# Row sums of a softmax over 39 pair sums a head, added on GpSimd, in place of 77 exponentials

### What does this kernel compute?

```python
def _L0_xattn_ref(hidden_states, encoder_hidden_states, mask_A, mask_B, Wq, Wk, Wv, Wo, bo, ...):
    q = hidden_states @ Wq
    k = encoder_hidden_states @ Wk
    v = encoder_hidden_states @ Wv
    ...
    logits = jnp.einsum('bhqd,bhkd->bhqk', q, k) * scale
    ...
    logits = logits + col_bias[None, None, :, :]
    probs = jax.nn.softmax(logits, axis=-1)
    out = jnp.einsum('bhqk,bhkd->bhqd', probs, v)
    out = out.transpose(0, 2, 1, 3).reshape(B, HW, HEADS * HEAD_DIM)
    out = out @ Wo + bo
    out = out + residual
    return out
```

### Which lines change?

After the exponential of a tile, GpSimd adds keys 0 to 37 of each head to keys 38 to 75 and copies key 76 beside them, into a buffer `pairs` of 39 numbers a head; VectorE's row sum reads that buffer in place of `prob`. There is one such buffer: GpSimd fills it once VectorE has summed the tile before. In the schedule GpSimd's step stands behind the normalisation of the tile before. The setup's `bias_a` now lies in `pairs`.

```diff
@@ step_of
-    return steps + tile("sum", t + 2) + rest
+    return steps + tile("sum", t + 2) + tile("half", t + 3) + rest
@@ buffers
-        bias_a = sb("bias_a", [P, LAYERS, TPB, MARKED])
+
+        pairs = sb("pairs", [P, HEADS, KEYS // 2 + 1])
+        bias_a = pairs[:, 0:MARKED].rearrange("p h k -> p (h k)")[:, 0:LAYERS * TPB * MARKED].rearrange(
+            "p (l j m) -> p l j m", j=TPB, m=MARKED)
@@ VectorE
             def denominators(l, t):
                 n = l * TILES + t
-                dve.wait_ge(s_exp, n + 1)
-                nc.vector.tensor_reduce(tot[:, t % RING], by_head(prob[:, t % RING]), AX.X, ALU.add).then_inc(s_sum, 1)
+                dve.wait_ge(s_pairs, n + 1)
+                nc.vector.tensor_reduce(tot[:, t % RING], pairs[:], AX.X, ALU.add).then_inc(s_sum, 1)
                 dve.wait_ge(s_sum, n + 1)
                 nc.vector.reciprocal(rec[:, t % RING], tot[:, t % RING]).then_inc(s_rec, 1)
@@ GpSimd
+            def add_pairs(l, t):
+                n = l * TILES + t
+                pool.wait_ge(s_exp, n + 1)
+                if n >= 1:
+                    pool.wait_ge(s_sum, n)
+                else:
+                    pool.wait_ge(s_bias, 2)
+                of_head, half = by_head(prob[:, t % RING]), KEYS // 2
+                nc.gpsimd.tensor_tensor(pairs[:, :, 0:half], of_head[:, :, 0:half], of_head[:, :, half:2 * half], ALU.add)
+                nc.gpsimd.tensor_copy(pairs[:, :, half:], of_head[:, :, 2 * half:]).then_inc(s_pairs, 1)
...
-            run({"split": split_w, "scale": scale_w, "x": first_x, "residual": split_x, "sums": sums, "sum": normalise})
+            run({"split": split_w, "scale": scale_w, "x": first_x, "residual": split_x, "sums": sums, "half": add_pairs,
+                 "sum": normalise})
```

More of the change, by code:

```diff
@@ L305, in build @@
         s_scores, s_biased, s_max, s_shift = sem("s_scores"), sem("s_biased"), sem("s_max"), sem("s_shift")
+        s_pairs = sem("s_pairs")
         s_exp, s_sum, s_rec, s_prob = sem("s_exp"), sem("s_sum"), sem("s_rec"), sem("s_prob")
@@ L721, in marks @@
                 wide = [P, LAYERS, TPB, MARKED]
-                for side, to in ((0, bias_a), (1, bias)):
-                    last = nc.vector.tensor_tensor(to[:], side_bias[:, side].unsqueeze(1).unsqueeze(3).to_broadcast(wide),
+                for side, to in ((0, bias_a), (1, bias[:])):
+                    last = nc.vector.tensor_tensor(to, side_bias[:, side].unsqueeze(1).unsqueeze(3).to_broadcast(wide),
                                                    in_place[:, :, side].unsqueeze(2).to_broadcast(wide), ALU.mult)
@@ L726, in marks @@
                 dve.wait_ge(s_bias, 1)
-                nc.vector.tensor_tensor(bias[:], bias[:], bias_a[:], ALU.add).then_inc(s_bias, 1)
+                nc.vector.tensor_tensor(bias[:], bias[:], bias_a, ALU.add).then_inc(s_bias, 1)
             def split_w(l, piece):
```

### What did one profiled run look like?

How to read it: one execution, slowest core, us unless ns; L and a number is a source line. 1 busy time by engine, 2 the same in 40 slices (tenths; PEclk the granted TensorE clock), 3 DMA queues, 4 the chain that set the end, 5 groups by cost and what they waited for, 6 DMA issues and landing times.

```text
span 474.6 us, 6458 instructions
## 1 busy us (share of the span) xinstructions
PE 447.1 (94%) x2524; PEld 334.5 (70%) x2524; DVE 351.8 (74%) x408; ACT 276.2 (58%) x501; POOL 211.1 (44%) x125
## 2 busy tenths in 40 slices
PE   8888799999899999999999999999999999997986
PEld 4776587666567577876786668777677668886875
DVE  5669787979685775789866777788966768888821
ACT  3666675655557686566646676565654657544520
POOL 2373445643535464365524536355642433343430
PEclk9999999999999999999999999999999999999999
DMA  7322000001100100201110000010010000000001
GB/s 244 85 83 57 22 1 0 23 0 23 45 1 22 24 1 1 61 7 46 44 46 22 24 22 1 22 46 22 23 46 0 0 2 0 1 12 12 12 22 33
DMA packets 9238, 13.78 MB, mean 29 GB/s; under 512 B 991, under 2 KB 3500, under 8 KB 9209
## 3 DMA queue, kind: packets, MB, share of 16 engines
q1 hardware_dynamic: 9032, 12.99, 9.6%
q10 hardware_dynamic: 176, 0.39, 0.2%
HBM read 12.33 MB, written 1.05 MB: 28 GB/s over the span
## 4 chain that ended last, share of the span: by engine, by line
PE 72%; DVE 20%; ACT 6%; issue 1%; POOL 0%; DVEq 0%
PE ps L540 21%; PE ps L510 20%; PE ps L437 9%; PE ps L517 8%; DVE prob L775 5%; DVE mx L768 5%; PE ps L475 3%; DVE tot L782 3%; PE ps L484 3%; DVE m_lo L755 2%; PE ps L524 2%; PE ps L463 2%; ACT pT L628 2%; PE ps L425 1%; PE ps L386 1%
## 5 line engine op out<-in xcount | busy, mean ns | idle before, releaser
L850 POOL TENSOR_TENSOR prob<-prob,rec 128x1232 f32<-128x1232 f32 x64 | 144.1, 2252 | 162.5 <-DVE rec L784 162.5
L540 PE MATMUL ps<-pT,vw 128*128 128x512 f32 (+3 forms) x400 | 159.8, 515 | 1.9 <-DVE xT L789 1.9
L628 ACT COPY pT<-ps 128x512 f32<-128x512 f32 x128 | 68.6, 588 | 64.7 <-PE ps L517 64.6
L768 DVE TENSOR_REDUCE mx<-ps 128x16 f32<-128x1232 f32 x64 | 91.9, 1437 | 8.3 <-PE ps L510 6.6
L775 DVE TENSOR_TENSOR prob<-ps,mx 128x1232 f32<-128x1232 f32 x64 | 92.3, 1442 | 6.4
L510 PE MATMUL ps<-m_hi,xT_hi 128*128 128x512 f32 (+1 forms) x192 | 86.0, 448 | 10.6 <-DVE prob L775 8.6
L782 DVE TENSOR_REDUCE tot<-prob 128x16 f32<-128x1232 f32 x64 | 91.3, 1426 | 0.0
L540 PEld LDWEIGHTS ps<-pT,vw 128*128 128x128 f32 (+1 forms) x400 | 67.1, 190 | 25.0 <-issue 21.8
L820 POOL TENSOR_TENSOR w_lo<-w_sb,w_hi 128x512 fp32r<-128x512 f32 (+1 forms) x32 | 40.6, 1270 | 77.6 <-ACT w_hi L577 77.5
L643 ACT ACTIVATE prob<-prob 128x1232 f32<-128x1232 f32 x48 | 59.4, 1239 | 17.4 <-DVE prob L775 17.3
L510 PE MATMUL ps<-m_hi,xT_lo 128*128 128x512 f32 (+1 forms) x192 | 68.1, 355 | 0.0
(11 more groups left out here) (87 smaller groups left out, 511.7 us busy)
## 6 DMA issues: line engine op xcount, KB each, us to landing
w_sb<-in_w SPq DMA_DIRECT2D x40, 256.0 KB, 2.7
xT<-in_x SPq DMA_DIRECT2D x4, 256.0 KB, 5.7
out_x<-out_sb SPq DMA_DIRECT2D x8, 128.0 KB, 1.8
ctx_sb<-in_ctx ACTq DMA_DIRECT2D x1, 308.0 KB
w_sb<-in_w SPq DMA_DIRECT2D x2, 128.0 KB, 2.3
vectors_sb<-in_vectors SPq DMA_DIRECT2D x1, 134.0 KB, 3.2
pT<-in_ranks ACTq DMA_DIRECT2D x1, 70.1 KB
idx_sb<-in_idx SPq DMA_DIRECT2D x1, 4.8 KB
```

Of the source, the lines that this page charges most:

```text
L540: mm = nc.tensor.matmul(ps[:, OUT_BANK, 0:tiles * P], vw[0:rows, b, c], pT[0:rows, b % 2, c, j * P:(j + tiles) * P], start=(c == 0), stop= ...
L628: last = nc.scalar.copy(to[:, 4 * i:4 * i + 4], ps[:, bank + i].rearrange("p (c n) -> p c n", n=P))
L768: nc.vector.tensor_reduce(mx[:, t % RING], by_heads, AX.X, ALU.max).then_inc(s_max, 1)
L850: nc.gpsimd.tensor_tensor(by_head(prob[:, t % RING]), by_head(prob[:, t % RING]), rec[:, t % RING].unsqueeze(2).to_broadcast([P, HEADS, KE ...
```

### How long did it take before?

| | us |
|---|---|
| time, median of 3 runs | 476.82 (476.31 to 479.13) |
| the profiled execution's own time | 476.39 |
| its span in the trace | 474.6 |
| ScalarE busy | 276.2 |
| chain of waits, share of TensorE | 72% |
| chain of waits, share of VectorE | 20% |
| of it maximum L768 / subtraction L775 / row sum L782 | 5% / 5% / 3% |

### What did the forecast say?

TensorE was taken to bound most of the kernel, busy 447.1 of 474.6 us; 3 to 5 us gained from its waits on VectorE led to a forecast of 473.5 us, range 468 to 478 us.

### What happened to the run time?

About level: a run takes 0.48% more time than it did.

The changed kernel takes 480.37 us (median of 18 runs, 478.36 to 484.03), the kernel before on the same chip 478.99 us (18 runs, 476.10 to 481.70). The ratio is 1.0048, 95% interval 1.0025 to 1.0071: 2.3 us, or about half a per cent, slower. (The two medians differ by only 1.4 us, the two means by 2.3 us. Of the 18 runs of the kernel before 7 took under 477 us, of those of the changed kernel none.) The profiled execution took 479.28 us and its span is 477.5 us, 2.9 us over the span before.

What follows compares the result with a forecast made beforehand.

Steps and rivals of the forecast that it cites:

- a term put at nothing: Whole kernel: the forecast held no term for a change of TensorE's granted clock, so no time was set against it.
- VectorE's 43 us: Row sums of 64 tiles: shortened from 1.43 to about 0.75 us each, 43 us of VectorE's 351.8, mostly becoming idle time.
- TensorE's 8.6 us of waits for VectorE's shift: Before score products: TensorE's waits for VectorE's shift, from which, with smaller waits, 3 to 5 us were to be gained.
- some smaller waits on VectorE: TensorE's waits on other VectorE results, counted with the 8.6 us as source of the 3 to 5 us gain.
- The prices of the sum: Per tile: row sum about 0.75 us, GpSimd's pair add and copy about 1.8 us; GpSimd's busy total about 320 us.
- The loop over GpSimd: Per tile: sum, reciprocal, normalise, pair add and copy, together about 5.05 us, just inside the shortest tiles' 5.35 us.
- the rival: About 20 short tiles: GpSimd loop passes 5.6 us, VectorE waits 0.3 to 0.5 us; about 484 us; slower-by-over-1% chance 0.17.
- the slack: Last tile: its sum comes about 1 us later, with two tiles of slack before it is needed.
- GpSimd's own slack: GpSimd's busy time: 211.1 us were to become about 320, still under the span of 474.6 us.

### Why was the prediction wrong?

Forecast were 473.5 us, a gain of 3.3 us, by way of TensorE's waits for VectorE; measured is a loss of 0.48% (interval 0.25 to 0.71%), which is 2.3 us.

**The main cause of the slowdown is TensorE's clock.** In all 18 runs of the changed kernel the mean granted clock is 0.993 or less, while the kernel before has runs at 1.000 (13 of 57). In the profiled execution the clock falls twice to the 1.2 GHz level in the last 50 us, behind idle times of 2.38 and 2.27 us of TensorE, and costs 1.5 and 1.7 us. With dummy products in both idle times the changed kernel has runs at clock 1.000 again and they take 476.19 to 476.55 us, those of the kernel before, filled likewise, 476.19 to 476.58 us: the ratio to the kernel before went from 1.0048 to 1.0000 (0.9971 to 1.0029). Falls early in the kernel, which both kernels have in some runs, blur the medians (478.93 and 479.05 us filled); the runs without any fall do not have that. Apart from the clock, the change is worth next to nothing either way, and its time would have lain inside the range of 468 to 478 us. The step that failed first is therefore a term put at nothing: the prediction had none for the clock, whose row was 1.00 all through the one profiled execution of before; neither the spread of the three times (476.31 to 479.13 us) nor TensorE's idle time of 2.38 us at 430 us was read as a sign.

The first of the two falls came with no longer idle time at all. The same 2.38 us lay 1.28 us earlier, since the kernel had gained that much. With the kernel before moved the other way, by 2.15 us of dummy products ahead of that place, all of 11 runs had a fall in the clock, and the profiled one had it there.

The Trainium skill, in TensorE: Matmul & The Clock Gate, "What's actually happening", says that the chip judges TensorE's activity in a window that runs free and isn't started by the kernel. The traces agree in so far as one and the same idle time drew a fall at 431 us and none at 432 us. How far it is free of the kernel's own course they leave open: none of the 18 runs of the changed kernel was without a fall, against 13 of 57 of the kernel before.

**The size of the gain came out, its source did not.** The prediction said that most of VectorE's 43 us only makes idle time and that 3 to 5 us reach the end, out of TensorE's 8.6 us of waits for VectorE's shift and some smaller waits on VectorE. With the shorter sum alone and nothing added on GpSimd, the runs at full clock took 473.3 us against 476.3 us: 3.0 us. But none of the 8.6 us came back: that row is 8.6 us there too, and 10.0 us in the changed kernel. Some 2.5 us came from four waits that the trace puts down to ScalarE (2.0 us before, none after). Behind the row sum stands VectorE's residual add, behind that ScalarE's cast of it, and behind that the copy to `pT` for which TensorE waits; a shorter sum brings all of them forward. Another 0.6 us is the wait for the residual add of the last tiles, 0.67 us in place of 1.25. So the number of 3 us was in part luck.

The prices of the sum were near: the row sum took 794 ns (forecast 750), pair add and copy 1280 and 215 ns, together 1.50 us (forecast 1.8), GpSimd's busy time rose to 300.3 us (forecast 320). The loop over GpSimd stayed inside the shortest tiles: VectorE waited for pairs 4.0 us in 6 of 64 tiles, 1.56 of it at the last. So the rival, a GpSimd loop longer than a tile at 484 us, did not come.

**Two costs of the added GpSimd work were left out, and they ate nearly all of the gain.**

- "The last tile's sum comes about 1 us later, with two tiles of slack before it is needed." The step that failed is the slack: it was reckoned for the tile's own transposition, but VectorE works in order, and behind the last sum stands a residual add that TensorE waits for. The sum waited 1.56 us for its pairs, TensorE's idle time went from 1.25 to 2.27 us, and its next output came 1.02 us later after the last maximum. With that one tile summed directly, TensorE's idle time was 1.24 us, the second fall of the clock was gone, and the kernel took 477.23 us, ratio 0.9995 to the kernel before.
- GpSimd's added time was priced only against GpSimd's own slack. Three of four small VectorE operations of layer 1's normalisation were held until a pair add ended: 0.71, 0.42 and 0.95 us in place of 0.17 us, and alike in every profiled execution with the pair adds. They are on TensorE's path, and cost 1.57 us; without the pair adds all four took 0.17 us, and the kernel gained 1.5 us more up to tile 60. The Trainium skill, in GPSIMD Engine Reference, "Key points", says that GpSimd shares its SBUF interfaces with VectorE and that an instruction of VectorE collides with it in a two-port mode or with two SBUF inputs. The traces fit that if this operation, which has a single SBUF input and an SBUF output, ran in such a mode, which no run here shows. The maximum, the subtraction and the sum beside it kept their lengths.

The balance without the clock, from the traces: up to tile 60 the shorter sum gains 2.7 us, of which layer 1 takes back 1.57, so that some 1.1 us are left (measured: 1.18). The last tile costs 1.02 us against the kernel before (and the 0.6 us that the shorter sum alone gains there is not had). That leaves 0.1 to 0.2 us of gain; the runs at full clock, with the idle times filled, show 0.1 us (476.40 against 476.53 us, medians of 3 and 5 runs).

What stays open is what exactly makes a moment harmful: moved later by 1.3 us of dummy products, the changed kernel lost one of its two falls and kept the other, which came 1.3 us after TensorE had resumed.

### What carries over to other kernels?

Work moved to an idle engine is paid for in that engine's order at the end of the pipeline, and in the order of whoever waits for it: look at what stands behind the wait on the waiting engine, and let the last tile skip the detour. When the bottleneck engine is 94% busy, an engine beside it with 74% returns only what its waits on the path are worth, here 3 of 41 us. Such a wait can be booked to a third engine: look at what that engine waited for. An idle time of 2 us on TensorE is a risk of its own: small shifts anywhere ahead of it, also a gain, can turn it into 1.5 us at half clock, so compare kernels by their runs at one granted clock before trusting a difference of half a per cent, and look in the trace where the falls lie.

### What did the runs show of the hardware?

- A fall of the granted clock to 0.50 came behind idle times of TensorE of 1.7 to 2.4 us. The two of the changed kernel lasted 3 to 4 us and cost 1.5 and 1.7 us; one in the filled kernel before lasted over 6 us (26 to 32.5 us). The same 2.38 us brought no fall in one execution and one in another, and the same holds for the 1.7 us ahead of the first tile; in one execution the fall came 1.3 us after work had resumed.
- In some runs TensorE's first products are slow for longer: four of them took 2.76 us in place of 1.96, and the first layer's work began 1.2 us later. The granted clock reads 1.00 there in both.
- A VectorE operation on 4 numbers a partition, with one SBUF input and an SBUF output, did not end before the GpSimd add beside it did (0.95, 0.71 and 0.42 in place of 0.17 us), while reductions of 624 or 1232 numbers beside GpSimd work kept their mean times within 0.5%.
- GpSimd's f32 add of 608 elements took 1280 ns, less than its 1306 ns for 512 elements with rounded output and less than the 1.41 us drawn through two other shapes; a copy of 16 elements took 215 ns.
